# Narrow-head attention: single score and maxima banks, values in two halves, stacks read in two pieces

**Profiler page.** One profiled execution on the slowest core, in us unless ns is written; L12 is line 12 of the kernel. 1 busy time (PEld: TensorE's weight loads), 2 busy tenths in 40 slices (PEclk: granted clock), 3 DMA queues, 4 the chain that ended last, 5 costly groups with the idle time before them and its releaser, 6 DMA issues. The chain is left out here.

```text
span 4126.6 us, 58349 instructions
## 1 busy us (share of the span) xinstructions
PE 3501.6 (85%) x19850; PEld 2340.7 (57%) x19850; DVE 2695.9 (65%) x7261; ACT 2034.1 (49%) x5389; POOL 1022.9 (25%) x1027
## 2 busy tenths in 40 slices
PE   6899999886995688888689999998779767999985
PEld 4667767664553323322467777666545445788864
DVE  5788888764343566664487888877534367677766
ACT  4677677553221254565366776765522113455441
POOL 3212121223443011111211121223234442222213
PEclk9999999887997566776699999998889978999996
DMA  3230300002754312200205040001175510000010
GB/s 115 81 117 30 124 1 1 29 32 88 169 90 97 77 24 51 52 14 2 82 1 197 1 154 1 1 15 43 47 192 89 120 50 1 14 14 4 1 30 21
DMA packets 204781, 234.34 MB, mean 57 GB/s; under 512 B 21894, under 2 KB 191816, under 8 KB 203720
## 3 DMA queue, kind: packets, MB, share of 16 engines
q1 hardware_dynamic: 171496, 190.48, 15.1%
q0 software_dynamic: 32992, 40.14, 5.8%
HBM read 96.03 MB, written 133.73 MB: 56 GB/s over the span
## 5 line engine op out<-in xcount | busy, mean ns | idle before, releaser
L1691 ACT ACTIVATE p_prob<-bank,p_small 128x256 f32<-128x256 f32 (+3 forms) x1280 | 655.0, 518 | 238.1 <-DVE p_small L1863 221.1
L1863 DVE TENSOR_REDUCE p_small<-bank 128x1 f32<-128x256 f32 (+3 forms) x1280 | 588.3, 467 | 240.0 <-PE bank L1434 231.0
L2207 POOL TENSOR_TENSOR p_tm<-p_rope_a,p_rope_b 128x512 f32<-128x512 f32 x192 | 245.3, 1278 | 1435.9 <-DVE p_rope_b L1840 1421.6
L1696 ACT ACTIVATE p_prT<-bank 128x512 f32<-128x512 f32 x752 | 420.6, 602 | 362.2 <-PE bank L1442 357.5
L1442 PE MATMUL bank<-g_ident,p_prob 128*128 128x128 f32 x3008 | 442.5, 287 | 38.9 <-DVE p_prob L1872 21.4
L1430 PE MATMUL bank<-p_k,p_q 128*128 128x256 f32 (+2 forms) x1024 | 425.0, 415 | 54.5 <-ACT p_prob L1691 54.4
L1872 DVE TENSOR_SCALAR p_prob<-p_prob,p_small 128x256 f32<-128x256 f32 (+3 forms) x1280 | 416.5, 389 | 11.3
L1451 PE MATMUL bank<-p_prT,p_v 128*64 128x512 f32 (+1 forms) x1504 | 411.8, 602 | 0.3 <-ACT p_prT L1696 0.3
L1910 DVE TENSOR_REDUCE p_nmax<-bank 128x2 f32<-128x1024 f32 x256 | 311.0, 1222 | 152.2 <-PE bank L1491 151.2
L1442 PEld LDWEIGHTS bank<-g_ident,p_prob 128*128 128x128 f32 x3008 | 353.3, 147 | 60.5 <-DVE p_prob L1872 26.9
L1719 ACT ACTIVATE p_prT<-bank 128x512 f32<-128x512 f32 x512 | 278.5, 595 | 215.5 <-PE bank L1504 213.2
(11 more groups left out here) (299 smaller groups left out, 7316.9 us busy)
## 6 DMA issues: line engine op xcount, KB each, us to landing
sorted<-p_blank SPq DMA_DIRECT2D x32, 2304.0 KB, 19.0
p_w<-in_L_ffn_w SPq DMA_DIRECT2D x96, 256.0 KB, 4.3
p_h_in<-sorted SPq DMA_DIRECT2D x158, 144.0 KB, 2.6
p_k_st<-k_saved SPq DMA_DIRECT2D x16, 384.0 KB
p_q_st<-q_saved SPq DMA_DIRECT2D x16, 384.0 KB
g_stage<-in_L_ffn_wq SPq DMA_DIRECT2D x8, 512.0 KB, 4.2
g_stage<-in_L_ffn_wo SPq DMA_DIRECT2D x16, 256.0 KB, 5.6
second_sum<-g_res SPq DMA_DIRECT2D x8, 512.0 KB, 5.7
```

Source lines behind the costliest of these rows:

```text
L1691: act.activation(s.prob.ap[:, 0:s.o.w], s.use.ap[:, 0:s.o.w], ACT.Exp, bias=sm[:, 0, j:j + 1], accum_out=sm[:, 1, j:j + 1]).then_inc(s.use ...
L1696: act.activation(s.prT.ap, s.use.ap, ACT.Copy).then_inc(s.use.free[0].sem)
L1863: dve.tensor_reduce(s.o.sm.ap[:, 0, s.j:s.j + 1], s.use.ap[:, 0:s.o.w], axis=AX.X, op=ALU.max, negate=True).then_inc(made)
```

**Timings so far.**

- time, median of 3 runs: 4166.37 us (4159.51 to 4173.1)
- time of the profiled execution: 4128.61 us
- span of the profiled execution: 4126.6 us
- TensorE matmul busy: 3501.6 us (85%)
- VectorE busy: 2695.9 us (65%)
- ScalarE busy: 2034.1 us (49%)
- mean granted TensorE clock: 0.883
- the loop with `attend` steps: 1400.5 to about 1980 us

**Reference program.**

```python
q = (x @ Wq + bq).reshape(4, 512, 32, 8)
k = (x @ Wk + bk).reshape(4, 512, 8, 8)
v = (x @ Wv + bv).reshape(4, 512, 8, 8)
k, v = repeat(k, 4), repeat(v, 4)             # 4 query heads share one k/v head
attn = softmax(q @ k.T / sqrt(8))             # no mask, 512 x 512 per head
out  = (attn @ v).reshape(4, 512, 256) @ Wo + bo
```

**Patch.** All eight PSUM banks are single. `maximum` handles one head: one matmul and one reduce of 512 values, three banks in rotation. `attend` has three banks in rotation instead of two, and a `maximum` follows each `attend`. A `value` step is split into two steps of 256 queries each; they are due after the third and the fourth pair of `attend` steps (counting the pair that finished the key tile) where one step was due after the second. The lead of `maximum` is 48 single ones in place of 24 double ones. The stacks are read back in two pieces, groups 0 and 1 first, then 2 to 7, and the first `maximum` steps wait for the first piece alone.

```diff
@@ banks
-        twos = [ctx.enter_context(nc.psum_tensor(f"bank{2 * i}", [P, 2 * BANK], F32)) for i in range(4)]
-        self.banks = [Bank(twos[i // 2][:, i % 2 * BANK:(i % 2 + 1) * BANK], self.count(f"bank{i}_filled"), self.count(f"bank{i}_empty"))
-                      for i in range(8)]
-        self.pairs = [Bank(twos[i][:, :], self.count(f"pair{i}_filled"), self.count(f"pair{i}_empty")) for i in range(2)]
+        banks = [ctx.enter_context(nc.psum_tensor(f"bank{i}", [P, BANK], F32)) for i in range(8)]
+        self.banks = [Bank(b[:, :], self.count(f"bank{i}_filled"), self.count(f"bank{i}_empty")) for i, b in enumerate(banks)]
...
-        pairs, tring = Banks(self.pairs), Banks(self.banks[4:6])
-        oring, wring, first_ring = Banks(self.banks[6:7]), Banks(self.banks[7:8]), Banks(self.banks[0:4] + self.banks[7:8])
-        stacked = [self.count(f"p{ph}_qk{i}") for i in range(2)]
+        sring, tring = Banks(self.banks[0:3]), Banks(self.banks[3:6])
+        oring, wring, first_ring = Banks(self.banks[6:7]), Banks(self.banks[7:8]), Banks(self.banks[3:6] + self.banks[7:8])
+        stacked = [[self.count(f"p{ph}_qk{i}_{part}") for part in range(2)] for i in range(2)]
...
-            s = self.step("small_stack", A)
-            s.b, s.k_saved, s.saved, s.free, s.count = b, saved[0], saved, stack_read.get(b - 2), stacked[b % 2]
-            stack_ready[b] = s.count.up(16 * 2 * KV)
+            stack_ready[b] = []
+            for part, groups in enumerate((slice(0, 2), slice(2, SKV))):
+                s = self.step("small_stack", A)
+                s.b, s.k_saved, s.saved, s.free, s.groups, s.count = b, saved[0], saved, stack_read.get(b - 2), groups, stacked[b % 2][part]
+                stack_ready[b].append(s.count.up(16 * 2 * KV))
...
-                    for heads in ((2, 3), (0, 1)):
+                    for r in (2, 3, 0, 1):
                         s = self.step("maximum", A)
-                        s.b, s.qt, s.g, s.t, s.heads, s.use = b, qt, g, t, heads, pairs.take()
-                        s.ready, s.after = [stack_ready[b], singles_free], nmax_read[qt % 2]
+                        s.b, s.qt, s.g, s.t, s.r, s.use = b, qt, g, t, r, sring.take()
+                        s.ready, s.after = [stack_ready[b][min(qt, 1)]], nmax_read[qt % 2]
...
+                s.kv, s.kt, s.exps, s.use, s.va, s.v_ready, s.half = kv, kt, exps, ob[0], va.ap, [v_ready[b]], half
...
                         if r == KV - 1:
-                            later.append([1, lambda kv=kv, kt=kt, exps=exps, ob=ob: value(kv, kt, exps, ob)])
+                            for half in range(2):
+                                later.append([2 + half, lambda kv=kv, kt=kt, exps=exps, ob=ob, half=half: value(kv, kt, exps, ob, half)])
+                        yield
                         if r % 2:
-                            yield
                             tick()
...
-        LEAD = 24
+        LEAD = 48
...
@@ tensor_program
         elif s.kind == "maximum":
             w.wait_ge(s.use.before, *s.ready)
-            for i, r in enumerate(s.heads):
-                rows = cols(r * RT, ROWS)
-                ins = pe.matmul(s.use.ap[:, i * S:(i + 1) * S], A.q_st[s.b % 2][rows, s.g, cols(s.t * P, P)],
-                                A.k_st[s.b % 2][rows, s.g, :], start=True, stop=True)
-            ins.then_inc(s.use.full[0].sem)
+            rows = cols(s.r * RT, ROWS)
+            pe.matmul(s.use.ap, A.q_st[s.b % 2][rows, s.g, cols(s.t * P, P)], A.k_st[s.b % 2][rows, s.g, :],
+                      start=True, stop=True).then_inc(s.use.full[0].sem)
...
         elif s.kind == "value":
             w.wait_ge(s.use.before, *s.v_ready)
+            part = cols(s.half * S // 2, S // 2)
             for j, (pt, made) in enumerate(s.exps):
                 w.wait_ge(made)
-                ins = pe.matmul(s.use.ap[VR * j:VR * (j + 1), :], s.va[:, s.kt, s.kv, :], pt.ap,
-                                start=s.kt == 0, stop=s.kt == T - 1)
-            ins.then_inc(s.use.full[0].sem if s.kt == T - 1 else plan.values_weighed.sem)
+                ins = pe.matmul(s.use.ap[VR * j:VR * (j + 1), part], s.va[:, s.kt, s.kv, :], pt.ap[:, part],
+                                start=s.kt == 0 and s.half == 0, stop=s.kt == T - 1 and s.half == 1)
+            if s.half:
+                ins.then_inc(s.use.full[0].sem if s.kt == T - 1 else plan.values_weighed.sem)
...
@@ vector_program
-            dve.tensor_reduce(A.nmax[:, s.qt % 2, s.t, c0:c0 + 3:2], s.use.ap.rearrange("p (r n) -> p r n", r=2), axis=AX.X, op=ALU.max,
+            dve.tensor_reduce(A.nmax[:, s.qt % 2, s.t, c0:c0 + 1], s.use.ap, axis=AX.X, op=ALU.max,
                               negate=True).then_inc(s.use.free[0].sem)
...
@@ sync_program
-                sp.dma_start(ks[rows, :, :].bitcast(F32), plan.k_saved[s.b % 2].rearrange("m (d g) n -> (m d) g n", g=SKV)).then_inc(s.count.sem, 16)
+                sp.dma_start(ks[rows, s.groups, :].bitcast(F32),
+                             plan.k_saved[s.b % 2].rearrange("m (d g) n -> (m d) g n", g=SKV)[:, s.groups, :]).then_inc(s.count.sem, 16)
```

More of the change, by code:

```diff
@@ L223, in fence @@
         s = self.step("fence")
-        s.after = [(b.empty, b.uses) for b in self.banks + self.pairs]
+        s.after = [(b.empty, b.uses) for b in self.banks]
         s.after += [c.now() for c in (self.scalar_made, self.vector_made, self.pool_made)]
@@ L1047, in peaks_of_all @@
                     if store:
-                        for _ in range(2):
+                        for _ in range(4):
                             next(steps)
@@ L1068, in attend, with value @@
             otm, va = o_tm_of[b], v_aug_of[b]
-            def value(kv, kt, exps, ob):
+            def value(kv, kt, exps, ob, half):
                 if not ob:
@@ L1073, in value @@
                 s = self.step("value", A)
-                s.kv, s.kt, s.exps, s.use, s.va, s.v_ready = kv, kt, exps, ob[0], va.ap, [v_ready[b]]
+                s.kv, s.kt, s.exps, s.use, s.va, s.v_ready, s.half = kv, kt, exps, ob[0], va.ap, [v_ready[b]], half
                 s.o = None
+                if half == 0:
+                    return
                 weighed = s.use.full if kt == T - 1 else self.values_weighed.up()
@@ L1123, in tail @@
             ol.users.append(s.use.full)
-        LEAD = 24
+        LEAD = 48
         for _ in prelude(0, first_ring):
             pass
-        singles_free = [(x.empty, x.uses) for x in self.banks[0:4]]
         peaks = peaks_of_all()
@@ L1145, in small_attention @@
             for qt in range(4):
-                for _ in attend(b, qt):
+                for n, _ in enumerate(attend(b, qt)):
                     next(peaks, None)
-                    next(side, None)
+                    if n % 2:
+                        next(side, None)
             for _ in side:
@@ L1719, in scalar_program @@
             act.activation(s.pt.ap, s.use.ap, ACT.Exp).then_inc(s.use.free[0].sem)
-        elif s.kind == "value" and s.kt == T - 1:
+        elif s.kind == "value" and s.o:
             w.wait_ge(s.use.full, s.o.after)
@@ L1908, in vector_program @@
             w.wait_ge(s.use.full, s.after)
-            c0 = 2 * s.heads[0] + s.g % 2
-            dve.tensor_reduce(A.nmax[:, s.qt % 2, s.t, c0:c0 + 3:2], s.use.ap.rearrange("p (r n) -> p r n", r=2), axis=AX.X, op=ALU.max,
+            c0 = 2 * s.r + s.g % 2
+            dve.tensor_reduce(A.nmax[:, s.qt % 2, s.t, c0:c0 + 1], s.use.ap, axis=AX.X, op=ALU.max,
                               negate=True).then_inc(s.use.free[0].sem)
@@ L2369, in sync_program @@
                 w.wait_ge(s.k_saved)
-                sp.dma_start(ks[rows, :, :].bitcast(F32), plan.k_saved[s.b % 2].rearrange("m (d g) n -> (m d) g n", g=SKV)).then_inc(s.count.sem, 16)
+                sp.dma_start(ks[rows, s.groups, :].bitcast(F32),
+                             plan.k_saved[s.b % 2].rearrange("m (d g) n -> (m d) g n", g=SKV)[:, s.groups, :]).then_inc(s.count.sem, 16)
                 w.wait_ge(*s.saved)
-                sp.dma_start(qs[rows, :, :].bitcast(F32), plan.q_saved[s.b % 2, r].rearrange("m (d g) n -> (m d) g n", g=SKV)).then_inc(s.count.sem, 16)
+                sp.dma_start(qs[rows, s.groups, :].bitcast(F32),
+                             plan.q_saved[s.b % 2, r].rearrange("m (d g) n -> (m d) g n", g=SKV)[:, s.groups, :]).then_inc(s.count.sem, 16)
         elif s.kind == "thought_constants":
```

**Effect.** The forecast was 4106 us, in a range of 4055 to 4172 us; 4042.57 us were measured.

A forecast was written before the change was run, and what follows sets the result against it. The prediction took the handover between TensorE and ScalarE over two attend banks as the loop's limit. Its terms, -64 + 4 - 10 = -70 us, less 10 us for the clock, gave -60 us: 4106 us, range 4055 to 4172 us.

The forecast's parts named there:

- a handover: In the attend loop, two attend banks make ScalarE wait 211.2 us for scores and TensorE 57.5 us for exp.
- The step that failed: the clock: In the loop, a clock staying near 0.70 stretches the denser TensorE work, taking 10 us off the gain.
- The size of the waits: In the loop, most of TensorE's exp wait and part of attend's spread go: 0.25 us a pair, 64 us.
- the spread of its `attend` matmuls: In the loop, two attends take 0.50 us with both banks free, 0.98 us when banks come free singly.
- The first stack piece: Ahead of the loop, reading the first piece of the stacks ends the 21.62 us wait some 10 us sooner.
- The longer lead of reduces: Ahead of the loop, the reduce-bound lead of 48 x 0.70 against 24 x 1.22 costs 4 us more.
- the forecast of 0.18 us more VectorE work a pair: In the loop, two reduces of 512 at 0.70 us replace one of 1.22; still under 2 us, costing nothing.
- The rival: In the loop, singly alternating attend and maximum string out four matmuls: 0.2 us more a pair, 4217 us; slower: chance 0.10.

**Why the prediction missed: the loop gained more, and the clock went the other way.**

**The main cause of the outcome.** The kernel became 127 us faster (4169.7 to 4042.6 us), where 60 us were forecast (4106 us). The main cause is that TensorE and ScalarE wait less for each other: the value matmuls now stand one short block behind each pair of score matmuls, and ScalarE's exps run beside them. ScalarE's wait for scores fell from 211.2 to 148.6 us and TensorE's from 57.5 us to none. Splitting and spreading the value steps alone, on the kernel before, gave 93 us (4176.6 to 4083.6 us in that set of runs), with those waits at 162.8 and 4.5 us. With single maxima and two `attend` banks the same step took the kernel from 4135.3 to 4027.0 us. That the spread counts and not the short matmul rests on a smaller difference: putting both halves back behind one pair in the changed kernel took it from 4042.6 to 4083.0 us, with ratios whose intervals just overlap, and gave the time of the whole step at that place (4073.4 us).

**What bounds the loop.** The prediction called it a handover: no engine's work fills a pair's 2.26 us, and two `attend` banks make TensorE and ScalarE wait for each other. The runs bear that out for the kernel before. But the prediction gave the credit to the third bank and the shorter block together. They are not additive: with a whole value step the third bank took the kernel from 4135.3 to 4073.4 us; with the spread halves it brought nothing (4027.0 us on two banks, 4042.6 on three, intervals that overlap). After the change the handover is no longer the limit at the half level of the clock: from 1620 to 1660 us TensorE is listed busy in all of the 40 us, ScalarE in 24.8 and VectorE in 28.2.

**The step that failed: the clock.** The prediction expected the granted clock to stay near 0.70, so that a denser TensorE would lose 10 us again. The clock in the loop rose to 0.76 instead, and that gained time. The trace shows how much, when the `attend` matmuls are counted by the level at which they start, two to a pair (times include the projections and outputs woven into the loop):

| kernel | us at half level, `attend`, us a pair | us at full clock, `attend`, us a pair |
|---|---|---|
| before | 345.3, 253, 2.73 | 232.1, 258, 1.80 |
| after | 226.9, 193, 2.35 | 256.0, 318, 1.61 |
| before, halves spread | 238.4, 200, 2.38 | 269.7, 311, 1.73 |
| single maxima, two banks, whole value step | 345.5, 261, 2.65 | 228.7, 250, 1.83 |
| single maxima, two banks, halves spread | 139.0, 109, 2.55 | 334.5, 402, 1.66 |

An estimate from these rows: with the pairs kept at their levels, the cheaper pairs save 67 to 72 of the loop's 94.6 us (577.4 to 482.8 us), and the pairs that moved to full clock save the other 22 to 28 us, where a loss of 10 us was forecast. For the halves alone on the kernel before it is 45 to 52 us and 17 to 25 us. With single maxima and two banks, where spreading the halves took the loop from 574 us at 0.70 to 474 us at 0.85, only 33 to 39 us come from cheaper pairs and 62 to 67 us from the clock. So part of what the order of the work gains comes through the clock; why an order gets more or less of it was not isolated.

**The size of the waits.** 64 us was forecast for the loop, 0.25 us a pair, from TensorE's 57.5 us of named wait and a part of the spread of its `attend` matmuls. At unchanged levels 67 to 72 us were measured, so this term was nearly right. The spread is a poor gauge of it: on two banks and single maxima, spreading the halves shortened the loop by 100 us, while the busy time of the `attend` matmuls fell only from 218.4 to 208.3 us.

**Profile and median.** The largest other part of the miss is no term of the sum. The profiles show 95 us less, the medians 127 us. The profiled execution of before, 4128.6 us at a mean clock of 0.883, was its fastest; the 27 executions of that kernel beside the experiments lie at 4143.9 to 4198.9 us and a mean clock of 0.867 to 0.883. The four executions of the changed kernel lie at 4016.2 to 4069.0 us and 0.889 to 0.906. What makes up these 32 us, the profiles don't show. The 67 us between the forecast gain and the measured one are then about 35 us of clock, about 5 us of waits and these 32 us, less some 6 us net outside the loop (8 us given back behind it, 2 us more gained ahead of it).

**The other terms.** The first stack piece was forecast to end the start wait 10 us sooner; it was 11.2 us (21.9 against 10.7 us without and with the piece). The longer lead of reduces was put at 4 us and took 1.6 us (28.3 us from the first `maximum` to the first `attend` before, 29.9 after). A reduce of 512 took 0.68 us where 0.70 was estimated, but the forecast of 0.18 us more VectorE work a pair, 46 us in all, was too high: records of neighbouring reduces overlap, and VectorE's busy time in the loop rose only from 336.8 to 343.3 us. It cost next to nothing there, as forecast; TensorE waited 7.6 us for maximum banks.

**The rival.** Slower was to come from single maxima and `attend` steps strung along two engines' releases, 0.2 us more a pair. It didn't happen: at full clock four score matmuls still start within 0.2 us and take 0.50 us each. Single maxima, with the stack pieces and the lead of 48, were even a gain, from a ratio of 0.9777 to 0.9679 with halves on two banks, from 1 to 0.9899 with whole steps; the pieces explain 11 us of each at most. The same two kernels with halves differ by 34 us in the loop (508 and 474 us) and by the clock in it (0.77 and 0.85), while a pair at full clock takes 1.48 and 1.46 us.

**What to carry to other kernels.**

When two engines hand banks to each other, look at what the first one does between the handovers: a long block of other matmuls behind every second pair leaves one pair with nothing to hide its exps. Split that block and put a part behind each pair, before spending PSUM banks on more depth; here that gave 93 us with no bank added, and the extra bank then gave nothing. And read a loop at each clock level by itself, in stretches that are wholly at one level: a change that removes waits can also move the share of time at the upper level, here a quarter of the loop's gain, which no sum of idle times shows.

**What the runs showed of the hardware that was not expected.**

The clock of one and the same kernel varies from execution to execution, and the time with it: the kernel before took 4143.9 us at a mean granted clock of 0.883 and 4198.9 us at 0.867, the changed kernel 4016.2 us at 0.906 and 4069.0 us at 0.889. That is 31 to 34 us for 0.01.

The order of the same matmuls moved the loop's clock between 0.62 and 0.85. The lowest was the kernel with one whole value block, and the transposes that finish a head, behind the same pair (loop 602 us), the highest the one with single maxima and halves spread on two banks (474 us). The Trainium skill, "TensorE: Matmul & The Clock Gate", section "A second HAM failure mode: psum-queue depth-cycling", tells of a kernel whose small idle times between groups of matmuls make the clock change between its two levels, at a cost in throughput. The traces here agree that both levels (0.50 and 1.00) alternate in this loop and that the kernels with less waiting mostly spend more time at the upper one: ScalarE's wait for scores is 240.6, 211.2, 148.6 and 131.7 us in the loops with a clock of 0.62, 0.70, 0.76 and 0.85. Which of the two drives the other, no run here separates. And idle time as the profile shows it doesn't decide alone: the changed kernel ran at 0.50 from 1620 to 1660 us while TensorE was listed as busy in all of the 40 us:

```profile
1620.00:1660.00 40.00, 40.00 (x264) 12.49 (x256) 28.23 (x47) 24.79 (x46) 4.08 (x8) 0.50 0.01 2
```
